# Three gathered and two dense positions per body, with one undivided layout burst, in a product-key expert kernel

**Trace summary.** How to read it: one execution, slowest core, us unless ns; L and a number is a source line. 1 busy time by engine, 2 the same in 40 slices (tenths; PEclk the granted TensorE clock), 3 DMA queues, 4 the chain that set the end, 5 groups by cost and what they waited for, 6 DMA issues and landing times.

```text
span 9537.9 us, 199805 instructions
## 1 busy us (share of the span) xinstructions
PE 7290.6 (76%) x59987; PEld 6846.4 (72%) x59987; DVE 6518.2 (68%) x33094; ACT 4572.8 (48%) x13754; POOL 6323.7 (66%) x6332
## 2 busy tenths in 40 slices
PE   8975777877777877877877877877877787787773
PEld 8953767767767767777777777776776776776763
DVE  4577677677677677667667767767767767767763
ACT  2242544544544544554554554454454454455442
POOL 0054777777776776776776776776676677677777
PEclk9997888878888888888888888888888888888886
DMA  5522656656655655655655665665665665565653
GB/s 182 165 91 81 206 168 203 204 167 194 212 169 190 210 172 185 207 181 177 209 187 170 211 192 164 207 200 165 200 207 165 194 213 167 189 213 170 193 174 99
DMA packets 599441, 1729.48 MB, mean 181 GB/s; under 512 B 132148, under 2 KB 175800, under 8 KB 598200
## 3 DMA queue, kind: packets, MB, share of 16 engines
q0 software_dynamic: 294912, 805.70, 27.9%
q1 hardware_dynamic: 251712, 876.85, 27.7%
q10 hardware_dynamic: 51688, 33.67, 1.2%
HBM read 1678.47 MB, written 18.61 MB: 178 GB/s over the span
## 4 chain that ended last, share of the span: by engine, by line
PE 49%; DVE 25%; issue 7%; ACT 6%; POOL 2%; DVEq 0%; DMA 0%; ACTq 0%; POOLq 0%
PE ps L1168 13%; PE ps L1197 11%; PE ps L1207 9%; PE ps L1183 9%; DVE big L1376 6%; DVE scratch L1363 4%; DVE big L1397 4%; PE ps L1151 4%; DVE scratch L1278 3%; PE ps L1141 3%; POOL big L988 2%; DVE scratch L1273 2%; ACT scratch L1061 2%; ACT scratch L1005 1%; ACT scratch L1078 1%
## 5 line engine op out<-in xcount | busy, mean ns | idle before, releaser
L988 POOL DMA_INDIRECT big<-in_table,scratch x6144 | 6132.4, 998 | 2523.4 <-issue 2000.5
L1183 PE MATMUL ps<-scratch 64*128 64x128 f32 x11776 | 1222.3, 367 | 1092.0 <-DVE big L1376 1071.1
L1207 PE MATMUL ps<-big,scratch 128*128 128x128 f32 x12288 | 1776.4, 306 | 219.4 <-ACT scratch L1078 123.5
L1183 PEld LDWEIGHTS ps<-scratch 64*128 64x128 f32 x11776 | 1056.5, 263 | 1227.0 <-issue 1205.4
L1078 ACT ACTIVATE scratch<-ident,scratch 128x128 f32<-128x128 f32 x6144 | 1873.6, 390 | 40.4 <-PE ps L1207 27.7
L1376 DVE TENSOR_TENSOR big<-big,ps 128x512 f32<-128x512 f32 x1472 | 942.0, 681 | 1376.7 <-PE ps L1183 1376.7
L1207 PEld LDWEIGHTS ps<-big,scratch 128*128 128x128 f32 x12288 | 1675.2, 219 | 277.0 <-ACT scratch L1078 122.3
L1061 ACT ACTIVATE scratch<-scratch 128x128 f32<-128x128 f32 x2944 | 930.0, 390 | 1739.7 <-DVE scratch L1363 1739.7
L1168 PE MATMUL ps<-scratch,big 128*128 128x128 f32 x11776 | 1478.3, 283 | 171.2 <-ACT big L1053 87.9
L1168 PEld LDWEIGHTS ps<-scratch,big 128*128 128x128 f32 x11776 | 1399.7, 195 | 226.0 <-ACT big L1053 123.5
L1397 DVE CUSTOM_DVE_ANT_0 big<-big,scratch 128x128 f32<-128x128 f32 x6144 | 1366.7, 285 | 176.2 <-DMA big<-in_table,scratch 174.8
(11 more groups left out here) (107 smaller groups left out, 5945.0 us busy)
## 6 DMA issues: line engine op xcount, KB each, us to landing
big<-in_down_t SPq DMA_DIRECT2D x736, 512.0 KB
big<-in_up_t SPq DMA_DIRECT2D x736, 512.0 KB
big<-in_table,scratch POOLq DMA_INDIRECT x6144
big<-in_x SPq DMA_DIRECT2D x168, 448.0 KB, 3.9
scratch<-hmid ACTq DMA_DIRECT2D x188, 64.0 KB, 2.0
out_h<-scratch ACTq DMA_DIRECT2D x142, 64.0 KB, 1.6
big<-scratch SPq DMA_DIRECT2D x35, 256.0 KB, 2.3
scratch<-big SPq DMA_DIRECT2D x35, 256.0 KB, 2.3
```

What stands on the lines that cost most here:

```text
L988: pool.indirect_dma_start(out=rows[:, k, :], out_offset=None, in_=table, in_offset=bass.IndirectOffsetOnAxis(ap=experts[w.buf][:, k:k + 1] ...
L1183: last = pe.matmul(work_ps[(2 * c + side) % G_BANKS][:, i, :], hot1[c % HOT_BUFS][part, i * EXP:(i + 1) * EXP], hot2[c % HOT_BUFS][part, i ...
L1207: last = pe.matmul(up_ps, diag[:, i * P:(i + 1) * P], rows[:, head * TOPK + k, D:ROW], start=(head == 0 and k == 0), stop=(head == HEADS - ...
```

**Old kernel.**

| What | Value |
|---|---|
| time, median of 3 runs | 9537.69 us (9531.83 to 9540.96) |
| profiled execution, its own time | 9539.8 us |
| its span in the trace | 9537.9 us |
| PE, DVE, ACT, POOL busy | 7290.6, 6518.2, 4572.8, 6323.7 us |
| mean granted TensorE clock | 0.853 |
| last four gathered positions, from 9272 us to 9530 us | 258 us, of which POOL 190.32 us |
| chain that ended last | PE 49%, DVE 25%, issue 7%, ACT 6% |

**Computes.**

```python
qh = (q_tok @ Wq.T + bq).reshape(-1, H, 2, HALF)
sub_scores = jnp.einsum('nhcf,hcef->nhce', qh, keys)
s, idx = jax.lax.top_k(sub_scores, K)                 # 8 of 128, for each half
all_scores = (s[:, :, 0, :, None] + s[:, :, 1, None, :]).reshape(-1, H, K * K)
best_s, best_pos = jax.lax.top_k(all_scores, K)       # 8 of the pairs
indices = jnp.take_along_axis(all_idx, best_pos, axis=-1)
x = jax.nn.gelu(jnp.einsum('nd,nhkd->nhk', q_tok, w_down_embed[indices]))
out = jnp.einsum('nhk,nhkd->nd', x * jax.nn.softmax(best_s, axis=-1), w_up_embed[indices])
```

**Modification.** A body has 3 gathered and 2 dense positions: 28 bodies and 2 gathered positions as the tail, 56 dense positions in place of 46 and 86 gathered in place of 96. A dense position has 12 head times in place of 16. The down table stays in the first six; all 16 items of the layout come in the second half of the sixth, with no head's work in between; the up table has the last six. The first three one-hot blocks are made in the second half of the fifth head time. The one-hot comparisons of DVE read the experts' numbers from PSUM (`split_ps`), so the copy `coef` shrinks to the pair weights that ACT needs; the transposes of the split become matmuls by halves of the identity; the candidates' numbers and a row of ranks are kept in PSUM, and the place of the turned `x` moves to the query bank, with a wait on the queries' bias.

```diff
-GATHERED, DENSE = 4, 2
+GATHERED, DENSE = 3, 2
...
-DENSE_PREPARED = {1: (4, 5, 1), 3: (7, 10, 2)}
+DENSE_PREPARED = {0: (3, 4, 1), 2: (6, 8, 2)}
...
-UP_AT = {10: 3, 11: 3, 12: 3, 13: 3, 14: 2, 15: 2}
+UP_AT = {6: 3, 7: 3, 8: 3, 9: 3, 10: 2, 11: 2}
...
-LAY_AT = [12] * 2 + [13] * 2 + [14] * 2 + [15] * 2 + [16] * 2 + [17] * 2 + [18] * 2 + [19] * 2
-FIRST_HOT_AT = 11
+LAY_AT = [11] * ITEMS
+FIRST_HOT_AT = 9
+WEIGHTS_TAKEN = {0: 0, HEADS: 1}
...
-        coef = take(3 * P // 2).rearrange("p (c t) -> p c t", c=3)
+        pair_weight = take(P // 2)
...
+        rank_ps = m.ps[:, 0, 3 * P // 2:3 * P // 2 + N_CAND]
+        cand_expert = m.ps[:, 0, 2 * P:2 * P + HEADS * N_CAND]
+        x_ps = m.ps[:, 1, 3 * P:4 * P]
...
             def turn(q, b):
                 pe.wait_ge(xn_made, q + 1)
+                if not (isinstance(q, int) and q == 0):
+                    pe.wait_ge(q_biased, q * 2)
...
-                    last = pe.transpose(split_ps[:, i, :], split[:, i].rearrange("p n k -> p (n k)"), m.ident[:, :])
+                    for side in range(2):
+                        part = slice(P // 2 * side, P // 2 * (side + 1))
+                        last = pe.matmul(split_ps[part, i, :], split[:, i, :], m.ident[:, part], start=True, stop=True)
...
-                dve.tensor_tensor(hits, bcast_last(top_no, N_CAND), bcast_mid(m.count[:, 0:N_CAND], HEADS * TOPK),
+                dve.tensor_tensor(hits, bcast_last(top_no, N_CAND), bcast_mid(rank_ps, HEADS * TOPK),
...
-                                             bcast_last(coef[:, row, c * HOT:(c + 1) * HOT], EXP), ALU.is_equal)
+                                             bcast_last(split_ps[:, row, c * HOT:(c + 1) * HOT], EXP), ALU.is_equal)
...
-                    if w.dense and at % DENSE_STEPS == 0:
-                        take_coef(w)
+                    if w.dense and at in WEIGHTS_TAKEN:
+                        take_weights(w.r * DENSE + WEIGHTS_TAKEN[at])
```

More of the change, by code:

```diff
@@ L743 @@
 PREP_AT, SPLIT_AT = 5, 6
-PLACE_1, PLACE_2 = (2, 3, 5, 6), (3, 5, 6, 8)
-DENSE_PREPARED = {1: (4, 5, 1), 3: (7, 10, 2)}
-DENSE_LOADED = {0: (2, 5), 2: (5, 10)}
+PLACE_1, PLACE_2 = (2, 4, 5), (4, 5, 7)
+DENSE_PREPARED = {0: (3, 4, 1), 2: (6, 8, 2)}
+DENSE_LOADED = {1: (4, 8), 2: (7, 9)}
 HALF_HEADS = HEADS // 2
@@ L915, in build_experts @@
         cand = take(HEADS * N_CAND)
-        cand_expert = take(HEADS * N_CAND)
         top = take(HEADS * TOPK)
@@ L938, in build_experts @@
         e2_no = take(HEADS * TOPK, U32)
-        split = take(3 * P).rearrange("p (c n k) -> p c n k", c=3, n=2)
-        coef = take(3 * P // 2).rearrange("p (c t) -> p c t", c=3)
+        split = take(3 * P // 2).rearrange("p (c k) -> p c k", c=3)
+        pair_weight = take(P // 2)
         hot1 = [take(HOT * EXP) for _ in range(HOT_BUFS)]
         hot2 = [take(HOT * EXP) for _ in range(HOT_BUFS)]
-        x_ps = m.ps[:, 0, 0:P]
-        split_ps = m.ps[:, 0, P:4 * P].rearrange("p (c t) -> p c t", c=3)
+        split_ps = m.ps[:, 0, 0:3 * P // 2].rearrange("p (c t) -> p c t", c=3)
+        rank_ps = m.ps[:, 0, 3 * P // 2:3 * P // 2 + N_CAND]
+        cand_expert = m.ps[:, 0, 2 * P:2 * P + HEADS * N_CAND]
+        x_ps = m.ps[:, 1, 3 * P:4 * P]
         q_ps = m.ps[:, 1, :].rearrange("p (h i) -> p h i", i=P)
@@ L1060, in scale_hot @@
                     hot = hot2[c % HOT_BUFS][:, i * EXP:(i + 1) * EXP]
-                    last = nc.scalar.activation(hot, hot, ACT.Copy, scale=coef[:, 2, t:t + 1])
+                    last = nc.scalar.activation(hot, hot, ACT.Copy, scale=pair_weight[:, t:t + 1])
                 last.then_inc(hot_scaled, 1)
@@ L1112, in _ @@
                 copy_turned(q, to)
+                if q == 1:
+                    act.dma_start(dense_h, hmid[:, GATHERED + 1, :]).then_inc(dense_in, 16)
                 bias_queries(q, 0)
@@ L1345, in split_pairs, with take_weights @@
                 dve.wait_ge(split_step, r * 3 + 3)
[L1346 to L1355, removed]
+                dve.tensor_copy(split[:, 0], e1_no)
+                dve.tensor_copy(split[:, 1], e2_no)
+                dve.tensor_copy(split[:, 2], weight[GATHERED]).then_inc(split_made, 1)
+            def take_weights(d):
+                dve.wait_ge(split_turned, d + 1)
+                dve.tensor_copy(pair_weight, split_ps[:, 2, :]).then_inc(coef_made, 1)
             def make_hot(w, c):
@@ L1461, in run @@
                         add_dense(w.d)
+            dve.tensor_copy(rank_ps, m.count[:, 0:N_CAND])
             dve.wait_ge(h_in[0], 16)
@@ L1484 @@
 BIG = 36864
-SCRATCH = 12600
+SCRATCH = 11600
 def build(nc, x, txt, tok_wT, tok_b, cls, pos, wq, wk, wv, wr, alpha, beta, ffn_wqT, ffn_bq, keysT, table,
```

**Estimate beforehand.** Down and up were taken as bound by PE, the layout by the exchange of DVE and PE. A period of 107, 2 and 43 us is 152; 56 periods plus 1089 us give about 9600, likeliest 9590, range 9370 to 9790 us.

**After the run.** The edit cost 6.2% of the run time.

The changed kernel takes 10133.54 us (median of four runs, 10114.62 to 10144.63), against 9539.33 us for the kernel before in the same comparison: 1.0622 times as long, 95% interval 1.0602 to 1.0642, or 594 us more. The forecast was 9590 us, in a range of 9370 to 9790 us.

The account below looks back on a forecast made before the run.

Parts of the forecast that it names:

- the term for the added preparation: In down and up: taking in half a position's preparation, 2.5 instead of about 2, adds 2 us of PE and waiting.
- The burst: Layout's 16 items in one piece, at DVE's and PE's exchange at the lower clock: 38 to 47 us, taken as 43.
- POOL's gathers were forecast to run on: During the burst, POOL's gathers continue as far as the row buffers reach; no separate size given.
- The carried parts: Down, 52 us, and up, 55 us, bound by PE, keep their six head times: 107 us a period carried over.
- The operands in PSUM save nothing: DVE's operation that reads PSUM already takes the same 1.28 us a pair as the one that doesn't: no saving.
- The direction: Whole kernel 0.7% slower; chances: slower 0.5, same 0.1, faster 0.4, the strongest faster way being 146 us a period, 9265 us.

**Why the prediction was wrong.**

The main cause of the slower kernel is the body of 3 gathered positions: it costs 1292 us, more than the 692 us that the undivided burst of the layout gains. With the burst and the PSUM operands but bodies of 4, the kernel took 8841.69 us; with bodies of 3 instead, and the schedule that goes with them, 10133.54 us. 915 us of that come with ten more dense positions, for which TensorE is busy 847 us longer; 377 us come with an input that arrives late.

A period is one dense position, computed against the whole table, with the gathered work beside it; that work is counted in head times, one for each of a gathered position's 8 heads, 12 to a period now and 16 before. The prediction put a period at 152 us: 107 us for the down and up parts carried over from the kernel before, 2 us for half a position's preparation more, 43 us for the burst, against a break-even of 150.9 us. Measured were 162.7 us: 7.4 us more by the late input, about 2 by the carried parts, 1 by the burst.

- *The step that failed* is the term for the added preparation, "2 us of PE and waiting". It counted the work of the preparation and did not ask when its input arrives. With three row buffers, the buffer for the position two ahead is the one just given back, so its load is issued one head time before use, by ACT, whose queue has gelu work ahead of it. DVE waited 768.5 us for it in 84 places, and PE with its weight loads 496 us in turn. With the input in a buffer of its own the changed kernel took 9756.42 us, 377 us less and inside the predicted range, and a period 155.3 us; with only the load made as late in the kernel before, that kernel took 485 us more.
- *The burst* was right: 44 us measured against 43, DVE and PE in turn at TensorE's lower clock (mean granted clock 0.61 and 0.55 over two bursts; 0.5 is the lower level). POOL's gathers were forecast to run on in it as far as the row buffers reach. In one burst that held: after 7 of them POOL waited 44.7 us for PE to free rows. In the other, after 13, it waited 38.7 us for the next position's expert numbers.
- *The carried parts* were short by 2 us a period: 155.3 − 44 = 111 us, against 109, with the input in time. At 56 periods that is most of the 166 us by which 9756 us lies above the predicted 9590.
- *The operands in PSUM save nothing*: right. Alone they gave 9533.73 us against 9536.83 us.
- *The direction*, slower, was right, and not by the missed wait: with the input in time the kernel still took 2.3% more than before. But it was put at 0.5 against 0.4 for faster, and the forecast gave the change as one sum, so it never saw that its parts pull apart. The burst alone, in bodies of 4, brings 692 us. Before that run the time was put at 9770 us, with 8 us for each of the four head times in which no layout is left. Measured, 12 head times take only 10.2 us a period less than 16, or 2.6 us for each of the four. That fits the rows, in which gathers go on during the burst and the two head times behind it take 16 us, but what makes them so cheap was not tried by itself. By these estimates that is also why the body of 3 loses: it drops head times of 2.6 us and adds dense positions of 125 us.

The loads of 64 KB from `hmid`, a median of 2.0 us from issue to landing before, took a median of 2.7 us in the changed kernel and 5.4 us with only the load made late, and 6.8 us in one wait of DVE, in which the table stream and the gathers kept the DMA engines busy to 0.89. The Trainium skill says, in "Trainium Kernel Development and Optimization", section "Key Constraints", that DMAs issued from the SP, ACT and POOL queues run on the same 16 engines and interleave. These rows agree with it.

What stays open: the split of the 915 us was read from busy times (847 us of PE), not tried by a run of its own, and bodies of 3 also moved the burst and the preparations to other head times, which no run did alone.

**What to carry to other kernels.**

When a ring of buffers gets shorter, compute for each reader which slot it takes, when that slot was given back, and how far ahead of use its load can still be issued; a load that was free may become a wait in every turn. Price the parts of a combined change apart: here the undivided burst, with operands in PSUM that changed nothing by themselves, made the kernel 7.3% faster, and the shorter body turned the whole into a loss. And price a unit of work by what a period changes when one is taken out, not by the average time of a stage; see, too, which engine is nearly full, as the price may not hold the other way.

**What the runs showed of the hardware.**

Moving one operand of DVE's large comparisons and products from SBUF to PSUM left DVE nearly as it was (684 to 679 ns for the one-hot comparison) but shortened POOL's gathers from 998 to 953 ns each, 277 us of POOL over 6144 of them, in the run with bodies of 4, the spread layout and only the operands moved. The page before, and the page of that run:

```profile
L988 POOL DMA_INDIRECT big<-in_table,scratch x6144 | 6132.4, 998 | 2523.4 <-issue 2000.5
```

```profile
L990 POOL DMA_INDIRECT big<-in_table,scratch x6144 | 5855.8, 953 | 2795.5 <-issue 2005.1
```

The trace shows which gathers became shorter. Before, a gather that ran at the same time as a one-hot comparison took 1116 ns in the mean, and one beside the comparison or the product of 128x1280 elements 1273 or 1386 ns, against a median of 946 ns of all gathers. With an operand in PSUM the same three groups took 948, 949 and 948 ns. The Trainium skill states in "SBUF — State Buffer", section "Who interferes with whom", that a DVE instruction with two SBUF inputs contends with a GpSimd instruction that reads SBUF. These rows agree with it, though no run changed one operation at a time. The kernel's time did not move, and POOL's idle time grew by nearly as much, 272 us.
